# Expert products with the weights stationary: hidden tile made transposed, weights copied by ScalarE

**Trace summary.** The page is one execution under the profiler, slowest core; times in us unless marked ns, Lnnn a source line. Parts: engine busy times, 40 slices in busy tenths (PEclk is TensorE's granted clock), DMA queues, the critical chain, the costliest instruction groups (busy, mean ns, idle before and its releaser), DMA issues.

```text
span 787.5 us, 18638 instructions
## 1 busy us (share of the span) xinstructions
PE 688.1 (87%) x4274; PEld 576.3 (73%) x4274; DVE 530.5 (67%) x2689; ACT 487.3 (62%) x1262; POOL 544.3 (69%) x789
## 2 busy tenths in 40 slices
PE   4999997999589897775787799999999998999991
PEld 3888897789467696763466678888888887888881
DVE  4777764267889859996798689555445445666662
ACT  2566676789377786655886455555555554555551
POOL 6999976367789654378566776777777777774441
PEclk9999997899699898896998699999999999999996
DMA  6996641565068333411881232333332223555544
GB/s 187 292 284 203 196 134 41 162 202 149 0 166 225 104 115 100 122 42 41 225 196 36 76 80 74 83 84 87 84 84 81 76 77 115 177 166 142 173 134 126
DMA packets 112645, 101.19 MB, mean 128 GB/s; under 512 B 13566, under 2 KB 95107, under 8 KB 112552
## 3 DMA queue, kind: packets, MB, share of 16 engines
q1 hardware_dynamic: 103016, 82.25, 38.0%
q0 software_dynamic: 8672, 17.08, 6.4%
q10 hardware_dynamic: 864, 0.79, 0.3%
HBM read 62.51 MB, written 38.46 MB: 128 GB/s over the span
## 4 chain that ended last, share of the span: by engine, by line
PE 56%; DVE 15%; POOL 14%; issue 6%; ACT 4%; DMA 3%; SPq 2%; POOLq 0%; DVEq 0%; ACTq 0%
PE PS L1615 11%; PE PS L1639 10%; PE PS L1640 10%; PE PS L1631 6%; PE PS L1522 4%; PE PS L1534 4%; POOL q L553 3%; POOL xx L566 3%; PE PS L1592 3%; POOL rstd L571 2%; PE PS L1624 2%; PE PS L1572 2%; DVE AJ L1242 2%; POOL slots_dram L606 1%; DVE X L1277 1%
## 5 line engine op out<-in xcount | busy, mean ns | idle before, releaser
L606 POOL DMA_INDIRECT slots_dram<-rows_sb,slot_i x128 | 127.3, 995 | 38.2 <-issue 34.4
L1357 DVE TENSOR_TENSOR xb<-PS,W2b 128x341 f32<-128x341 f32 x142 | 73.1, 515 | 110.0 <-ACT W2b L838 108.9
L1615 PEld LDWEIGHTS PS<-w2T,yb 128*128 128x128 f32 (+1 forms) x852 | 117.4, 192 | 29.6 <-issue 2.8
L838 ACT ACTIVATE W2b<-PS 128x341 f32<-128x341 f32 x142 | 64.7, 456 | 96.3 <-PE PS L1640 96.3
L1615 PE MATMUL PS<-w2T,yb 128*128 (+1 forms) x852 | 118.8, 276 | 1.4 <-ACT yb L852 1.4
L1639 PE MATMUL PS<-w1T,W2b 128*128 x284 | 106.6, 457 | 0.0
L1640 PE MATMUL PS<-w3T,W2b 128*128 x284 | 105.8, 455 | 0.0
L852 ACT ACTIVATE yb<-PS 128x384 f32<-128x384 f32 x142 | 69.6, 490 | 12.9 <-PE PS L1631 3.3
L1640 PEld LDWEIGHTS PS<-w3T,W2b 128*128 128x128 f32 x284 | 54.7, 193 | 28.0 <-issue 1.1
L1534 PEld LDWEIGHTS PS<-W2b,gT 128*128 128x128 f32 x512 | 63.3, 196 | 8.8 <-issue 4.6
L1631 PE MATMUL PS<-ident,xb 128*128 128x128 f32 x426 | 69.6, 272 | 0.0
(11 more groups left out here) (288 smaller groups left out, 1698.7 us busy)
## 6 DMA issues: line engine op xcount, KB each, us to landing
W2b<-slots_dram SPq DMA_DIRECT2D x142, 66.0 KB
AJ<-in_adj SPq DMA_DIRECT2D x32, 256.0 KB, 3.3
adjT_dram<-AT SPq DMA_DIRECT2D x32, 256.0 KB, 3.2
W1b<-in_L_ffn_W SPq DMA_DIRECT2D x64, 128.0 KB, 2.3
W2b<-in_L_ffn_W SPq DMA_DIRECT2D x64, 128.0 KB, 2.3
AT<-adjT_dram SPq DMA_DIRECT2D x32, 256.0 KB, 3.2
b2b<-y_dram SPq DMA_DIRECT2D x52, 128.0 KB
X<-in_x SPq DMA_DIRECT2D x32, 128.0 KB, 3.6
```

The source lines that it names most:

```text
L606: gp.indirect_dma_start(slots_dram, bass.IndirectOffsetOnAxis(ap=slot_i[:, j, k:k + 1].bitcast(mybir.dt.uint32), axis=0), rows_sb[:, j], N ...
L838: act.activation(sg[:, v % 2], ps[1 + v % 2][:, 0:H], ACT.Silu).then_inc(e_silu, 1)
L1357: dve.tensor_tensor(hh[:, v % 2, 0:H], ps[3 + v % 2][:, 0:H], sg[:, v % 2], ALU.mult).then_inc(e_hh, 1)
L1615: last = pe.matmul(ps[6 + v % 2][:, 0:D], hhT[0:h, v % 2, c], w2T[0:h, bass.ds(e_of_y, 1), c].rearrange("p o d -> p (o d)"), start=(c == 0 ...
```

**Starting point.**

| What | Value |
| --- | --- |
| time, median of 3 runs (lowest to highest) | 788.31 us (788.03 to 790.33) |
| profiled execution's own time, its span | 789.25 us, 787.5 us |
| last stage, about | 443 to 773 us of the span |
| 560 to 640 us: PE, PEld, DVE, ACT, POOL busy | 80.00, 66.08, 39.76, 46.35, 60.88 us |
| 768 to 787 us: PE, DVE, ACT busy | 3.01, 5.62, 2.32 us |
| whole span: PE, PEld, DVE, ACT, POOL busy | 87%, 73%, 67%, 62%, 69% |

**Task.**

```python
flat = x.reshape(-1, C)
probs = softmax(flat @ router_w.T)
topk_probs, topk_idx = top_k(probs, 2)
topk_probs = topk_probs / (sum(topk_probs) + 1e-09)
gates = ...                                    # (tokens, experts), zero but for the two chosen
h1 = einsum('nc,ehc->neh', flat, w1)
h3 = einsum('nc,ehc->neh', flat, w3)
h = silu(h1) * h3
y = einsum('neh,ech->nec', h, w2)
out = einsum('ne,nec->nc', gates, y)
x = x + out
```

**Patch.**

- `w1T` and `w3T` become one tile `w13T`, padded with zeros from 341 to 384 columns. In each turn ScalarE loads the expert's number into a register and copies that expert's 768 columns into one of two fixed buffers (`w13_now`).
- The up products have these weights as the stationary operand, 128 columns at a time, and the transposed tokens as the moving one: six matmuls per tile, whose result is the hidden tile already transposed. The three transposes and ScalarE's copy of their result are gone, and with them one step of the pipeline. Silu and the product run over 384 columns for 341.
- TensorE loads only the expert's number for the down product; the table that held two numbers in one is gone.
- The ring of outputs has 64 tiles for 48. The second half's dispatches go between the scatters of tiles 3 to 10, for 3 to 18. The closing sums have other buffers and other turns. Two waits ahead of the second routing's matmuls in turn 9 are gone, since these have a PSUM bank of their own.

```diff
-    RING = 48
+    RING = 64
...
-        w1T = sb("w1T", [D, E, H])
-        w3T = sb("w3T", [D, E, H])
+        w13T = sb("w13T", [D, E, 2, HC * P])
...
-        YS = [t[:, i * D:(i + 1) * D] for t in (wflat, gflat, b2flat) for i in range(RING // 3)]
+        YS = [t[:, i * D:(i + 1) * D] for t in (wflat, gflat, *b2half) for i in range(RING // 4)]
...
-        hh = in_xb(2, HC * P)
-        hhT = in_yb(2, HC, P)
+        hhT = in_xb(2, HC * P)
+        w13_now = [in_yb(2, HC * P), in_xbeta(2, HC * P)]
...
-        GIVEN = 96
-        GIVEN2 = 129
-        SUM_AT = [GIVEN + 2 * j for j in range(HB)] + [GIVEN2 + 3 * i // 2 for i in range(SUMS - HB)]
+        GIVEN = 105
+        GIVEN2 = 133
+        SUM_AT = [GIVEN + 8 * j // 5 for j in range(HB)] + [GIVEN2 + 4 * i // 3 for i in range(SUMS - HB)]
...
-        N_XT, N_H, N_MUL, N_HT, N_Y, N_SC = 1, 2, 3, 4, 5, 6
+        N_XT, N_W, N_H, N_MUL, N_Y, N_SC = 1, 1, 2, 3, 4, 5
...
             give_and_dispatch(0, 3, SUB * K, NTB * K)
-            give_and_dispatch(3, 19, NTB * K, NT * K)
-            for m in range(19, NG):
+            give_and_dispatch(3, 11, NTB * K, NT * K)
+            for m in range(11, NG):
                 give(m)
...
-                    act.activation(sg[:, v % 2], ps[1 + v % 2][:, 0:H], ACT.Silu).then_inc(e_silu, 1)
+                    act.activation(sg[:, v % 2], ps[1 + v % 2][:, 0:HC * P], ACT.Silu).then_inc(e_silu, 1)
+                m = n - N_W
+                if live(n, N_W, NG):
+                    if m in (0, NGB):
+                        act.wait_ge(q_etab, 1 + m // NGB)
+                    e_of = act.value_load(etab_i[0:1, m:m + 1], min_val=0, max_val=E - 1)
+                    reused(act, e_h, m, 2)
+                    act.activation(w13_now[m % 2].rearrange("p a h -> p (a h)"), w13T[:, bass.ds(e_of, 1)].rearrange("p o a h -> p (o a h)"), ACT.Copy).then_inc(e_w, 1)
...
-                m = n - N_HT
-                if live(n, N_HT, NG):
-                    v = (u - N_HT) % 4
-                    act.wait_ge(e_ht, m + 1)
-                    reused(act, e_y, m, 2)
-                    act.activation(hhT[:, v % 2].rearrange("p c s -> p (c s)"), ps[5][:, 0:HC * P], ACT.Copy).then_inc(e_hT, 1)
...
-                    dve.tensor_tensor(hh[:, v % 2, 0:H], ps[3 + v % 2][:, 0:H], sg[:, v % 2], ALU.mult).then_inc(e_hh, 1)
+                    dve.tensor_tensor(hhT[:, v % 2], ps[3 + v % 2][:, 0:HC * P], sg[:, v % 2], ALU.mult).then_inc(e_hh, 1)
...
-                both = pe.value_load(etab_i[0:1, bass.ds(n, 1)], min_val=0, max_val=E * E - 1)
-                e_of_h, e_of_y = both % E, both // E
                 m = n - N_Y
                 if live(n, N_Y, NG):
                     v = (u - N_Y) % 4
-                    pe.wait_ge(e_hT, m + 1)
+                    e_of = pe.value_load(etab_i[0:1, m:m + 1], min_val=0, max_val=E - 1)
+                    pe.wait_ge(e_hh, m + 1)
...
-                        last = pe.matmul(ps[6 + v % 2][:, 0:D], hhT[0:h, v % 2, c], w2T[0:h, bass.ds(e_of_y, 1), c].rearrange("p o d -> p (o d)"), start=(c == 0), stop=(c == HC - 1))
+                        last = pe.matmul(ps[6 + v % 2][:, 0:D], hhT[0:h, v % 2, c * P:(c + 1) * P], w2T[0:h, bass.ds(e_of, 1), c].rearrange("p o d -> p (o d)"), start=(c == 0), stop=(c == HC - 1))
...
-                    for c in range(HC):
-                        last = pe.transpose(ps[5][:, c * P:(c + 1) * P], hh[:, v % 2, c * P:(c + 1) * P], ident[:])
...
-                    pe.matmul(ps[1 + v % 2][:, 0:H], xsT[:, v % 2], w1T[:, bass.ds(e_of_h, 1)].rearrange("p o h -> p (o h)"), start=True, stop=True)
-                    pe.matmul(ps[3 + v % 2][:, 0:H], xsT[:, v % 2], w3T[:, bass.ds(e_of_h, 1)].rearrange("p o h -> p (o h)"), start=True, stop=True).then_inc(e_h, 1)
+                    pe.wait_ge(e_w, m + 1)
+                    for i in range(2):
+                        for c in range(HC):
+                            last = pe.matmul(ps[1 + 2 * i + v % 2][:, c * P:(c + 1) * P], w13_now[m % 2][:, i, c * P:(c + 1) * P], xsT[:, v % 2], start=True, stop=True)
+                    last.then_inc(e_h, 1)
...
                 if n == RANKS1:
-                    pe.wait_ge(e_xT, n)
-                    pe.wait_ge(e_ys, n - N_Y + 1)
                     ranks(1)
```

More of the change, by code:

```diff
@@ L168, in build @@
         etab = sb("etab", [P, NG])
-        etab_i = sb("etab_i", [1, NG + 8], mybir.dt.int32)
-        etab_f = sb("etab_f", [1, NG + 8])
+        etab_i = sb("etab_i", [1, NG], mybir.dt.int32)
         gidx = sb("gidx", [P, NGB])
@@ L239, in build @@
         R_of = [[h[:, SR * (i + 1):SR * (i + 2)].rearrange("p (t e) -> p t e", e=E) for i in range(7)] for h in b2half]
-        ranks_in = [(ps[0][:, 0:SR], ps[0][:, SR:2 * SR]), (ps[0][:, P:P + SR], ps[6][:, P:P + SR])]
+        ranks_in = [(ps[0][:, 0:SR], ps[0][:, SR:2 * SR]), (ps[5][:, 0:SR], ps[5][:, SR:2 * SR])]
         etmp_of = [h[:, SR * 3:SR * 3 + NGB * e].rearrange("p (g e) -> p g e", e=e) for h, e in zip(b2half, (E, 2 * E))]
@@ L260, in build @@
         xsT = in_w2b(2, P)
-        sg = in_w2b(2, H)
-        in_xb, in_yb, in_xp = (carver(t[:].rearrange("p a t c -> p (a t c)")) for t in (xb, yb, xp))
-        hh = in_xb(2, HC * P)
-        hhT = in_yb(2, HC, P)
+        sg = in_w2b(2, HC * P)
+        in_xb, in_yb, in_xbeta, in_xp = (carver(t[:].rearrange("p a t c -> p (a t c)")) for t in (xb, yb, xbeta, xp))
+        hhT = in_xb(2, HC * P)
+        w13_now = [in_yb(2, HC * P), in_xbeta(2, HC * P)]
         v_ = [in_xp(NTB) for _ in range(8)]
@@ L272, in build @@
         ya, ybb = (t[:].rearrange("p a t s -> p (a t s)") for t in (AJ, AT))
-        of_z = [b2half[1][:, i * T * D:(i + 1) * T * D] for i in range(6)]
+        xx_flat, th_flat = xx[:].rearrange("p a t c -> p (a t c)"), th[:].rearrange("p a t c -> p (a t c)")
+        of_z = [t[:, i * T * D:(i + 1) * T * D] for t, many in ((xx_flat, 4), (th_flat, 2)) for i in range(many)]
         z_y, z_sum = [of_z[0:2], of_z[2:4]], of_z[4:6]
@@ L324, in build @@
         e_xt = sem("e_xt"); e_xT = sem("e_xT"); e_is = sem("e_is"); e_gate = sem("e_gate"); e_h = sem("e_h"); e_silu = sem("e_silu"); e_hh = sem("e_hh")
-        e_ht = sem("e_ht"); e_hT = sem("e_hT"); e_y = sem("e_y"); e_ys = sem("e_ys"); e_sc = [sem(f"e_sc{i}") for i in range(4)]
+        e_w = sem("e_w"); s_w13 = sem("s_w13"); e_y = sem("e_y"); e_ys = sem("e_ys"); e_sc = [sem(f"e_sc{i}") for i in range(4)]
         o_in = [sem(f"o_in{i}") for i in range(LATE)]; o_b = sem("o_b"); o_out = sem("o_out")
@@ L533, in _ @@
             gp.iota(rank_e[:], pattern=[[-1, E]], base=E, channel_multiplier=0, allow_small_or_imprecise_dtypes=True).then_inc(s_ones, 1)
+            gp.memset(w13T[:, :, :, H:HC * P], 0.0).then_inc(s_w13, 1)
             gp.wait_ge(s_ones, 8)
@@ L714, in step @@
                     act.activation(hrel[:, v % 2, :, 0:D], ps_hr[:, 0:S].rearrange("p (t c) -> p t c", t=T), ACT.Copy).then_inc(hr_rdy, 1)
+            act.wait_ge(s_w13, 1)
             def turned_out(e):
@@ L717, in turned_out @@
                 p1, p3, p2 = turn_ps[e % 2]
-                act.activation(w1T[:, e], p1[:, 0:H], ACT.Copy)
-                act.activation(w3T[:, e], p3[:, 0:H], ACT.Copy)
+                act.activation(w13T[:, e, 0, 0:H], p1[:, 0:H], ACT.Copy)
+                act.activation(w13T[:, e, 1, 0:H], p3[:, 0:H], ACT.Copy)
                 act.activation(w2T[:, e, 0:HC - 1], p2[:, 0:(HC - 1) * D].rearrange("p (c d) -> p c d", d=D), ACT.Copy)
@@ L1192, in table_steps @@
                 etab_b = etab[:, b * NGB:(b + 1) * NGB]
[L1193 to L1203, removed]
+                qlink_(dve.tensor_copy(etab_i[:, b * NGB:(b + 1) * NGB], etab_b[0:1]))
                 dve.memset(hold[:], 0.0).then_inc(q_etab, 1)
@@ L1307, in _ @@
             route_logits(1)
-            qlink_(dve.memset(hh[:, :, H:HC * P], 0.0))
             def second_route(n):
@@ L1355, in ffn1 @@
                     dve.wait_ge(e_silu, m + 1)
-                    reused(dve, e_ht, m, 2)
-                    dve.tensor_tensor(hh[:, v % 2, 0:H], ps[3 + v % 2][:, 0:H], sg[:, v % 2], ALU.mult).then_inc(e_hh, 1)
+                    reused(dve, e_y, m, 2)
+                    dve.tensor_tensor(hhT[:, v % 2], ps[3 + v % 2][:, 0:HC * P], sg[:, v % 2], ALU.mult).then_inc(e_hh, 1)
                 m = n - N_XT
@@ L1621, in ffn1 @@
                     reused(pe, e_xT, m, 1)
-                    if isinstance(n, int) and n == RANKS1 + 1:
-                        pe.wait_ge(q_took, BLOCKS)
                     pe.transpose(ps[0][:, 0:P], XS[:, v, 0:D], ident[:]).then_inc(e_xt, 1)
[L1625 to L1629, removed]
-                    for c in range(HC):
-                        last = pe.transpose(ps[5][:, c * P:(c + 1) * P], hh[:, v % 2, c * P:(c + 1) * P], ident[:])
-                    last.then_inc(e_ht, 1)
                 m = n - N_H
```

**After the run.** Run time went down by 2.5%.

| Kernel | Time, median (lowest to highest) | Ratio to before, 95% interval |
| --- | --- | --- |
| before | 788.71 us (788.03 to 790.33) | |
| after | 767.91 us (767.26 to 772.63) | 0.9745 [0.9705, 0.9785] |

The kernel became 20.8 us faster, against 770 us forecast in a range of 764 to 782. The profiled executions have spans of 787.5 us before and 766.5 us after.

A forecast was written before the change was run, and what follows sets the result against it. The prediction took TensorE, busy 80.00 of 80 us, to bound the last stage. From 788.3 us it took 18.5 for shorter turns and 1 for the last turn's chain, and added 1.5 for stalls: about 770 us, between 764 and 782.

The forecast's parts named there:

- TensorE's work per turn sets the last stage: Last stage: TensorE's 2.25 us turn loses 0.13 us as twelve passes (1.34) replace 1.47, 18.5 us over 142 turns.
- The schedule as a correction of 1 to 2 us: Last stage: 1 to 2 us taken off the gain for stalls where a load or sum waits for GpSimd's scatters.
- The ring of 64 and the moved sums give it room: Last stage: GpSimd, needing 302 us against 301 for the turns, gets slack from its head start, ring and moved sums.
- ScalarE off the path: Last stage: ScalarE's copy (0.77 us), Silu and output copy take 1.63 of a 2.12 us turn, if the register load hides.
- The rival: Last stage: start gaps and register load make ScalarE's turn 2.33 us, ending at about 800 us; chance of slower 0.11.
- The end of the pipeline: Last turn's chain: loses a transpose group and a ScalarE copy, about 1 us.

**Why the prediction was right, and where it was off.**

**TensorE's work per turn sets the last stage: right.** The forecast took a turn of 2.25 us apart, dropped the three transposes (0.33 us) and the two wide up products (0.57 each), and put in twelve passes of 0.112 us. The turn measured 2.12 us, as forecast. The stage to the end of the program became 325.8 us long for 344.3, 18.5 us less, which is 88% of the difference of the spans. That is the main cause of the gain, on a condition the forecast underrated (next point). It is partly luck that the 18.5 us measured are the 18.5 us forecast for the turns alone. From the first up product to the end of the last, the kernel gained 16.1 us, since the start of the stage took back 2 us that were not in the forecast; the end of the pipeline gave 2.45 us where about 1 was forecast.

**The schedule as a correction of 1 to 2 us: the waits it stood for did not come, and the schedule's weight was not seen.** The forecast saw that GpSimd, at 1.27 us an issue, needs 302 us for its 238 issues, just as long as 142 turns of 2.12 us, and took off 1 to 2 us for waits behind scatters. In the kernel after, TensorE's waits for other engines came to 3.4 us from 446 us on, in four places, and none is behind a scatter: in the two longest, 1.2 and 1.0 us, VectorE's closing sum waited for the store of an earlier sum to free its buffer. The kernel before had 3.9 us of such waits, 2.0 of them behind scatters at its first closing sum, for which the forecast gave no credit. The sum came out because the change also moved the closing sums, the first of which waits for the scatters of the first half's 71 tiles; how much hung on that was not seen. With the new products and the whole old schedule (the ring, the dispatches and the turns of the closing sums) the kernel took 783.4 us, only 6 us under the kernel before; with the old turns of the sums alone, 781.0 us; with the new schedule and the old products, 786.1 us against 789.2. Neither half brings more than about 6 us, both together bring 21: by these medians about 12 us of the gain exist only when TensorE is faster and the first sums stand where GpSimd's 71 scatters are done. The wait was shown in the chain with the whole old schedule: scatters up to 658 us, the load of their rows, VectorE at its sum until 663 us, and TensorE idle 13.7 us behind VectorE's hidden product, in the slowest of ten executions. It then restarts at the lower of its two clock levels (1.2 of 2.4 GHz): the granted clock was 0.50 while the first down product ran, which took 1.65 us, for 0.93 behind a short wait at full clock and 0.67 in a steady turn.

Each scatter in that chain keeps GpSimd 0.86 to 0.99 us, and the transfer of the last one takes 2.09 us to land. The Trainium skill, page "DMA: Bandwidth & Descriptors", section "Anatomy of one DMA — SWDGE (gpsimd) path", puts the fixed cost of a DMA issued there at about 2.0 us, mostly the receipt of the write. The 2.09 us of this trace are close to that; counted from the end of GpSimd's instruction (657.57 us) it was 2.51 us.

**"The ring of 64 and the moved sums give it room": half wrong.** The sums do. With the ring of 48 and the dispatches spread to tile 18, but the sums at their new turns, the kernel took 767.6 us, like the kernel after (767.9). In it TensorE waited at most 1.1 us at one place.

**ScalarE off the path: right per turn, with a price at the start.** The copy was forecast at 0.77 us and took 0.844; the three instructions sum to 1.68 us, for 1.63. The rival, in which start gaps of 0.2 us each make ScalarE's turn 2.33 us, did not come about: its idle time is mostly the wait for TensorE, and the register load shows as about 0.18 us ahead of the copy. With the copy and the register load left out, TensorE made 361 instructions in 40 us, against 360 with them. The time was 765.1 us, whose interval overlaps that of the kernel after. The traces show 1.1 us of the difference: the first up product of the stage waits for the first copy, and came 0.79 us after VectorE's last instruction ahead of it without the copy, 1.93 us with it. From the first up product to the end the two take the same, 324.2 us without the copy and 323.9 to 325.8 with it.

**The end of the pipeline: about 1 us forecast, 2.45 measured.** From the last up product to the end of the last down product it was 4.64 us and is 2.19. The forecast counted the transposes and the copy of one tile; two tiles stood in line there, each with its transposes, copy and down product.

**Not in the sum: the start.** The stage's first turns run at a low granted clock (0.56 over the first two turns after, 0.65 before), and there twelve passes cost more: from the first up product to the start of the third it is 447.24 - 440.68 = 6.56 us, and was 447.70 - 443.16 = 4.54. This took back 2 us, 1.6 of them in the up products themselves (2.90 and 2.56 us for 2.38 and 1.51). The stage also began 2.5 us earlier in the profiled executions. A shorter build of the expert table on VectorE was a candidate; with its instructions put back the kernel took 768.5 us, no measurable difference. The start of the stage varied from 439.5 to 444.8 us between executions with the same code up to there, and the 95% interval of the whole gain is 17 to 23 us, so chance may be all of it.

**What to carry to other kernels.**

Where a result must be transposed before it can be the next product's input, make the product with the operands swapped; the transposes go, and the price is read from a group of narrow passes that already stands in the profile. When the pacing engine gets faster, look up the next slowest engine's pace and move every wait on its progress to the turn at which it will be done: here the same 6% shorter turn was worth 6 us in the old schedule (789.2 to 783.4 us) and 18 us in the new one (786.1 to 767.9 us), by where the closing sums stood. A wait in an in-order queue stops all work behind it: the first sum placed nine turns earlier held TensorE for 11.8 us. What a sum placed too late costs was not measured.

**What the runs showed that was not expected.**

Weight loads that never pause cost next to nothing here: they were busy 80.00 of 80 us in the kernel after, and a pass of 128 columns with its own load took 0.112 us, where the wide products' rate, 0.57 us for two passes of 341 columns, would give 0.107. A stall of TensorE costs more than its length: behind the wait of 13.7 us the first down product took 1.65 us for 0.67 and the up products after it 2.56 us for 1.34, with a granted clock of 0.55 from 660 to 670 us. And the time at which the last stage starts varied by up to 5.3 us between executions (439.5 to 444.8 us) with the same code ahead of it, twice as much as the difference there between before and after.
